# Edge attention: two value products in a row every fourth step

## The diff under test

Where `weigh` ran once at the end of every second step, it now runs twice at the end of every fourth step: blocks 0 and 1 at steps 0 and 8, blocks 2 and 3 at steps 4 and 12. The numbers of instructions and all waits stay as they were.

```diff
-                    if step % 2 == 0:
+                    if step % 4 == 0:
                         quad, c = 1 - step // (STEPS // 2), step // 2 % C
                         of = k - 2 - quad
                         if live(i, of):
                             weigh(i, of, quad, c)
+                            weigh(i, of, quad, c + 1)
```

## The computation

```python
q = (x @ Wq + bq).reshape(B, N, H, hd)
k = (x @ Wk + bk).reshape(B, N, H, hd)
v = (x @ Wv + bv).reshape(B, N, H, hd)
scores = jnp.einsum('bihd,bjhd->bhij', q, k) / jnp.sqrt(hd)
scores = scores + col_bias[None, :, None, :]
attn = jax.nn.softmax(scores, axis=-1)
out = jnp.einsum('bhij,bjhd->bihd', attn, v).reshape(B, N, D)
return out @ Wo + bo
```

## Where the time went without the edit

| | before |
|---|---|
| median of three runs | 6162.62 us |
| profiled execution, its time | 6158.71 us |
| profiled execution, its span | 6156.9 us |
| TensorE (PE) busy | 4596.6 us, 75% |
| VectorE (DVE) busy | 4716.4 us, 77% |
| ScalarE (ACT) busy | 4043.8 us, 66% |
| GpSimd (POOL) busy | 3530.4 us, 57% |
| 1024 exponentials of attention (L2210) | 553.7 us busy, 593 ns each |
| 2048 instructions of `weigh` (L2089) | 273.0 us busy, 606 ns each |

### Its profile

How to read it: one execution, slowest core, us unless ns; L and a number is a source line. 1 busy time by engine, 2 the same in 40 slices (tenths; PEclk the granted TensorE clock), 3 DMA queues, 4 the chain that set the end, 5 groups by cost and what they waited for, 6 DMA issues and landing times. The chain is left out here.

```text
span 6156.9 us, 70881 instructions
## 1 busy us (share of the span) xinstructions
PE 4596.6 (75%) x16963; PEld 2061.0 (33%) x16963; DVE 4716.4 (77%) x4235; ACT 4043.8 (66%) x5165; POOL 3530.4 (57%) x1847
## 2 busy tenths in 40 slices
PE   8901746688777788777887778757982999998578
PEld 5600212233333333333333333333330333343423
DVE  6778659999999999999999999733225777775543
ACT  2211658888888888888888888623541677776334
POOL 4413449999999999999999999700001000000011
PEclk9999869999999999999999999957995899999589
DMA  3300553333233332333323332200001333231000
GB/s 65 58 31 34 185 205 105 110 108 113 98 112 114 111 106 99 114 113 115 106 99 114 113 114 92 72 29 4 0 0 58 82 73 83 71 83 29 0 14 16
DMA packets 196809, 500.16 MB, mean 81 GB/s; under 512 B 49847, under 2 KB 85840, under 8 KB 190872
## 3 DMA queue, kind: packets, MB, share of 16 engines
q1 hardware_dynamic: 185624, 482.07, 24.5%
q0 software_dynamic: 6272, 9.98, 1.4%
q10 hardware_dynamic: 4588, 4.59, 0.2%
HBM read 395.07 MB, written 101.47 MB: 81 GB/s over the span
## 5 line engine op out<-in xcount | busy, mean ns | idle before, releaser
L1214 POOL TENSOR_TENSOR scan_hg<-scan_h,scan_guard 128x1024 f32<-128x1024 f32 x768 | 1800.0, 2357 | 37.2 <-DVE scan_h L1295 7.1
L1295 DVE TENSOR_TENSOR_SCAN scan_h<-scan_decay,scan_ps_b 128x1024 f32<-128x1024 f32 x768 | 1751.8, 2281 | 26.0
L961 PE MATMUL scan_ps_y<-scan_ch,ident 128*128 128x512 f32 x3072 | 1508.3, 615 | 27.0 <-issue 14.8
L1221 POOL TENSOR_TENSOR scan_ch<-scan_hg,scan_c_rows 128x1024 f32<-128x1024 f32 x512 | 1206.7, 2357 | 0.0
L1188 ACT ACTIVATE scan_guard<-scan_after,scan_bias,scan_A 128x1024 f32<-128x1024 f32 x768 | 918.7, 1235 | 306.5 <-POOL scan_hg L1214 303.1
L931 PE MATMUL scan_ps_b<-scan_bc,scan_sel 96*128 96x512 bf16 x1536 | 472.1, 389 | 698.9 <-DVE scan_h L1295 630.4
L1289 DVE TENSOR_TENSOR scan_ps_b<-scan_du,scan_ps_b 128x1024 f32<-128x1024 f32 x768 | 926.3, 1206 | 6.1 <-PE scan_ps_b L931 3.6
L1182 ACT ACTIVATE scan_decay<-scan_delta,scan_A 128x1022 f32<-128x1022 f32 x768 | 829.1, 1138 | 80.8 <-DVE scan_h L1295 68.1
L2252 DVE TENSOR_REDUCE attn_peaks<-attn_ps_row 128x2 f32<-128x1024 f32 x512 | 622.6, 1224 | 221.9 <-PE attn_ps_row L2068 209.0
L961 PEld LDWEIGHTS scan_ps_y<-scan_ch,ident 128*128 128x128 f32 x3072 | 602.5, 197 | 564.1 <-issue 461.9
L2210 ACT ACTIVATE attn_probs<-attn_ps_col 128x512 f32<-128x512 f32 x1024 | 553.7, 593 | 227.4 <-PE attn_ps_col L2078 211.0
(11 more groups left out here) (378 smaller groups left out, 6824.2 us busy)
## 6 DMA issues: line engine op xcount, KB each, us to landing
scan_c_rows<-scratch_c SPq DMA_DIRECT2D x512, 512.0 KB, 3.7
scratch_q<-attn_parts SPq DMA_DIRECT2D x96, 192.0 KB, 3.0
attn_qs<-scratch_q SPq DMA_DIRECT2D x32, 576.0 KB
attn_ks<-scratch_k SPq DMA_DIRECT2D x96, 192.0 KB
scratch_bc<-pre_parts SPq DMA_DIRECT2D x16, 576.0 KB
target<-in_L_attn_edge_index SPq DMA_DIRECT2D x32, 256.0 KB, 3.7
scratch_u<-pre_u SPq DMA_DIRECT2D x16, 512.0 KB, 2.6
scratch_gate<-pre_gate SPq DMA_DIRECT2D x16, 512.0 KB, 3.4
```

The costliest lines, as they stand in the source:

```text
L961: last = nc.tensor.matmul(ps_y[:, q, :], w["ident"][:], ch[n % LAG][:, q, :], start=n == 0, stop=n == DST - 1)
L1214: nc.gpsimd.tensor_tensor(hg_of(n)[:], h[n % H_RING][:], guard[n % RING][:], ALU.mult).then_inc(multiplied, 1)
L1221: nc.gpsimd.tensor_tensor(ch[n % LAG][:], hg_of(n)[:], c_rows[c_slot(n)][:], ALU.mult).then_inc(pool_weighted, 1)
L1295: vec.tensor_tensor_scan(h[n % H_RING][:].rearrange("p s t -> p (s t)"), decay[n % RING][:].rearrange("p s t -> p (s t)"), ps_b[n % 2][:]. ...
```

## Expected

TensorE was taken to be bound by its order, waiting for exponentials two tiles back. Losses of 0.5 + 0.8 + 0.2 + 0.1 = 1.6 us a slot, about 50 us over 32 slots, taken as 43, gave 6205 us, range 6172 to 6236.

## On the chip

New time over old: 1.0072, so slower.

The changed kernel takes 6207.04 us (median of four runs, 6203.57 to 6210.31), the kernel before, in all its runs of the comparison, 6163.79 us. The ratio is 1.0072 with a 95% interval of 1.0055 to 1.0089: slower by 43 us. The forecast was 6205 us.

The account below looks back on a forecast made before the run.

Parts of the forecast that it names:

- bound by its order: Steady attention: TensorE nearly always works, but each column tile waits for the exponential two tiles back; a slot lasts 27.9 us.
- What is saved: Double products in attention: the second, directly behind the first, drops its transition, about 0.2 us four times a slot.
- What is lost, by groups: Three steps behind each double product: TensorE waits for ScalarE; net 0.2 to 0.5 us in three of four groups.
- The worst group: Steps 4 to 7: 0.85 us of product moved ahead of ScalarE's chain of exponentials, splits and copy shifts it, +0.8 us.
- The way to the other side: Exponentials catch up within three steps, spared transitions save 26 us, kernel ends at 6137 us; chance 0.07 faster by over 0.2%.

## Afterwards

### Why the prediction was right

**The main cause.** The kernel became 43 us slower because running the value products two at a time, every fourth step, takes away the pauses in which ScalarE worked off its exponentials, with only two column tiles of buffer to bridge them. ScalarE is dry for 1.7 us around the end of the double product and the limit in the three steps behind it. With exponentials of half the length in both kernels the difference fell from 43 to 11 us, and with exponentials of an eighth to 3 us, which the intervals do not tell from nothing; part of the 11 us, by the trace, was one late transfer and a lowered clock behind it. With VectorE's row maxima cut from 1220 to 692 ns in the changed kernel alone, its ratio to the uncut kernel before stayed (1.0076 against 1.0072).

**What binds the stage.** The forecast held that TensorE is nearly always at work but bound by its order, through the wait for the exponential two tiles back. It was so: the idle time of TensorE's operand loading that ends with an exponential went from 106 to 210 us, while TensorE's busy time in the same 400 us fell from 397 to 385 us.

**What is saved.** The forecast took 0.2 us for every second product that follows the first directly. In the trace two products hold TensorE 1.85 us and one 1.00 us, which saves 0.15 us, and the some 0.1 us ahead of each product is paid once instead of twice. With the products set apart again by a pair of row tiles the kernel took 33 us more, 0.25 us a pair. So the term was right, slightly small. The Trainium skill, "TensorEngine Tiling (Array Packing)", section Tiling Modes, says that changing the tiling mode drains TensorE. Here the product uses four tiles of 128 by 32 and its neighbours all 128 columns, and the trace agrees in that two products of one mode together are cheaper than two apart. No run separates a drain from the exposed load of the next operand.

**What is lost, by groups.** The forecast added 0.5 us for steps 0 to 4, 0.8 us for steps 4 to 8, 0.2 us for steps 8 to 12 and 0.1 us for steps 12 to 0 (its own text had said 0.2 to 0.5 us for each of the three milder groups): 1.6 us a slot. Measured in typical slots: 0.36, 0.59, 0.30 and 0.33 us, together 1.58 us. The sum is right, in part by luck, since its parts are off both ways. The worst group is the forecast one, for the forecast reason: ScalarE's splits and its copy stand between exponentials there, and the product moved ahead shifts that chain. It was put 0.2 us too high. The last group was put too low; the one slot that was read had a pause there that is not typical (from its step 12 to step 0 it took 7.34 us, a typical one 6.99 us), which may be why.

**From slots to the kernel.** 32 slots of 1.6 us make 50 us, of which the forecast kept 43 "since some waits will overlap". There is an overlap, but it is smaller. In the kernel before, five slots, four apart, each at a turn of the loop, take 0.6 to 0.9 us longer than the typical 27.6 us; there ScalarE comes late to its first exponentials. In the kernel after all full slots take 29.1 to 29.3 us: ScalarE's late start falls into the double product. That gives back 0.15 us a slot, some 4 us: over 28 slots the loss is 40.1 us, 1.43 us each. The profiled executions then lose nearly 7 us more in the last three slots, where the granted clock fell to 0.93 and 0.87 in the last two against 1.00 before, and the whole stage lost 47.5 us. The forecast had said that the clock should not matter; in these slots it did, by a part of 6.6 us. That 43 us met the difference of the medians to 0.3 us is luck, as the interval of the ratio reaches from 34 to 55 us.

**The way to the other side.** 6137 us was forecast if the exponentials caught up within three steps. With exponentials over 64 columns they do, and in the smoothest slots three of four groups were indeed 0.19 to 0.25 us shorter than those of the kernel before with the same cut. The whole did not get faster all the same: in steps 4 to 8, by the trace, VectorE then became the limit (0.35 us longer), and the slots scattered, in part because TensorE waited for transfers of keys and its clock fell after one such wait. That second limit was missing from the forecast; it changed nothing that shows in the measured time, since in the uncut kernel it hides behind ScalarE.

### What to carry to other kernels

When TensorE shares a short double-buffered hand-over with ScalarE, its other work is the padding that lets ScalarE catch up; moving that padding into one block saves entries and exits (here 0.25 us a pair) and costs more in waits (here some 0.65 us a pair, the 0.4 us net loss and the 0.25 us saved) wherever the steps left behind offer less work than ScalarE needs. Count, for each stretch between two blocks, all that the consumer must do in it, copies and splits included, and compare it with the producer's time. Read more than one repetition before a group is priced: the slot at a loop's turn is not like the others.

### What the runs showed of the hardware

- The time of an exponential does not fall in proportion to its length: a pair takes 1.08 us on ScalarE at 512 columns, 0.66 us at 256 and still 0.44 us at 64.
- A pause of one engine at the turn of a loop cost the kernel before 0.6 to 0.9 us at each of five turns and the kernel after next to nothing, since it fell under the work of another engine.
- A stall of TensorE was followed by a lower clock, and cost more than itself. After a wait of 2.03 us for a transfer the granted clock was 0.52 for 6.8 us, and a double product took 3.64 us instead of 1.92 us; 5.1 us were lost in all. In the last two slots of the changed kernel, where TensorE was busy 22.36 of 26.20 us and 23.03 of 27.10 us, the mean clock was 0.93 and 0.87.
- Removing the first limit of a schedule exposed a second one 0.35 us wide in the same steps, so an experiment that cuts one engine's work measures its share only down to the next engine.
